# Inverse roots of two layer norms: logarithm, exponential and Newton steps against one GpSimd power

**Profile.** How to read it: one execution, slowest core, us unless ns; L and a number is a source line. 1 busy time by engine, 2 the same in 40 slices (tenths; PEclk the granted TensorE clock), 3 DMA queues, 4 the chain that set the end, 5 groups by cost and what they waited for, 6 DMA issues and landing times.

```text
span 200.5 us, 4437 instructions
## 1 busy us (share of the span) xinstructions
PE 171.8 (86%) x1005; PEld 124.7 (62%) x1005; DVE 177.1 (88%) x1045; ACT 160.9 (80%) x579; POOL 140.9 (70%) x236
## 2 busy tenths in 40 slices
PE   2635999999999999999999999999999999999400
PEld 1314777677666777666777766667766677677200
DVE  1768349999999999999999999999999999987871
ACT  0322489899999999999999999999999999999621
POOL 4244825588888888888888888888888888876322
PEclk9999999999999999999999999999999999999975
DMA  5599876687679656666576666666531111122113
GB/s 123 127 244 228 195 211 160 184 209 203 178 213 260 176 166 170 180 184 179 139 206 172 174 178 179 182 173 177 153 97 52 50 41 38 36 81 78 54 52 105
DMA packets 70074, 30.11 MB, mean 150 GB/s; under 512 B 20000, under 2 KB 70048, under 8 KB 70048
## 3 DMA queue, kind: packets, MB, share of 16 engines
q1 hardware_dynamic: 68752, 29.44, 55.1%
q10 hardware_dynamic: 1296, 0.40, 1.1%
HBM read 21.43 MB, written 8.39 MB: 149 GB/s over the span
## 4 chain that ended last, share of the span: by engine, by line
DVE 61%; issue 12%; POOL 7%; ACT 7%; PE 3%; SPq 3%; DMA 3%; DVEq 1%; ACTq 0%; POOLq 0%
DVE z_ps L368 12%; DVE stats L384 11%; DVE e_junk L287 10%; DVE r L378 8%; DVE own_ps L391 5%; POOL o L234 4%; DVE own_ps L287 4%; ACT y L491 3%; ACT lnv L483 3%; DMA xe<-in_x 3%; DVE own_ps L341 2%; DVE var L329 2%; DVE own_ps L348 2%; SPq L160 2%; POOL u L226 1%
## 5 line engine op out<-in xcount | busy, mean ns | idle before, releaser
L234 POOL TENSOR_SCALAR o<-r,rstd,nmr 128x128 f32<-128x128 f32 x96 | 42.1, 453 | 9.7 <-DVE nmr L361 9.7
L548 PEld LDWEIGHTS sx_ps<-pT,x 128*128 128x128 f32 x256 | 32.4, 195 | 18.2 <-issue 18.2
L573 PE MATMUL z_ps<-W3c,y 128*128 128x128 f32 x256 | 37.0, 288 | 6.1 <-ACT y L463 5.8
L567 PEld LDWEIGHTS z_ps<-Wc,sx 128*128 128x128 f32 x256 | 34.1, 194 | 11.9 <-issue 11.0
L226 POOL TENSOR_TENSOR u<-x,b_bc 128x512 f32<-128x512 f32 x32 | 40.7, 1273 | 0.0
L207 POOL TENSOR_TENSOR prob<-prob,probinv 128x256 f32<-128x256 f32 x32 | 19.7, 614 | 28.2 <-DVE probinv L318 28.2
L573 PEld LDWEIGHTS z_ps<-W3c,y 128*128 128x128 f32 x256 | 31.0, 191 | 12.6 <-ACT y L463 12.4
L368 DVE SCALAR_TENSOR_TENSOR z_ps<-z_ps,rstd,g_bc 128x128 f32<-128x128 f32 x128 | 36.3, 352 | 1.2
L287 DVE CUSTOM_DVE_ANT_0 e_junk<-xe,own_ps 128x128 f32<-128x128 f32 x128 | 33.5, 302 | 3.0 <-DMA xe<-in_x 3.0
L548 PE MATMUL sx_ps<-pT,x 128*128 128x128 f32 x256 | 34.7, 280 | 1.1 <-ACT pT L444 1.1
L471 ACT ACTIVATE sq_junk<-z_ps 128x128 f32<-128x128 f32 x128 | 33.7, 278 | 1.6 <-PE z_ps L573 1.4
(11 more groups left out here) (61 smaller groups left out, 248.0 us busy)
## 6 DMA issues: line engine op xcount, KB each, us to landing
xe<-in_x SPq DMA_DIRECT2D x64, 128.0 KB, 3.3
x<-in_x SPq DMA_DIRECT2D x32, 256.0 KB, 3.5
out<-o SPq DMA_DIRECT2D x32, 256.0 KB, 2.3
adj<-in_adj SPq DMA_DIRECT2D x64, 64.0 KB, 2.8
W_sb<-in_L_gnn_W ACTq DMA_DIRECT2D x3, 64.0 KB, 2.9
W_sb<-in_L_gnn_W SPq DMA_DIRECT2D x1, 64.0 KB, 2.4
b_bc<-in_L_gnn_b ACTq DMA_DIRECT2D x1, 64.0 KB, 4.2
b_bc<-in_L_gnn_ln_b ACTq DMA_DIRECT2D x1, 64.0 KB, 4.3
```

What stands on the lines that cost most here:

```text
L234: last = pool.tensor_scalar(o[g % RING][:, s, :], r[g % 4][:, s, :], rstd[(g + 1) % 4][:, 1, s:s + 1], nmr[g % 4][:, s:s + 1], op0=ALU.mul ...
L548: last = T.matmul(sx_ps[:, s * P:(s + 1) * P], xt[g % RING][:, s, :], pT[g % 2][:, s, :, :].rearrange("p t i -> p (t i)"), start=True, sto ...
L567: T.matmul(z_ps[g % 3][:, s, :], sx[g % 2][:, s * P:(s + 1) * P], Wc[:, :], start=False, stop=False)
L573: last = T.matmul(z_ps[g % 3][:, s, :], y2[g % 2][:, s * P:(s + 1) * P], W3c[:, :], start=False, stop=s == TG - 1)
```

**Timings so far.**

| | us |
|---|---|
| median of 3 runs | 203.84 (202.42 to 204.94) |
| profiled execution, its own time | 202.27 |
| span of the profile | 200.5 |

**Task.**

```python
def _layernorm(x, axis=-1, eps=1e-05):
    m = jnp.mean(x, axis=axis, keepdims=True)
    v = jnp.var(x, axis=axis, keepdims=True)
    return (x - m) / jnp.sqrt(v + eps)

# h = x (8, 2048, 128); adj (8, 2048, 2048); k = 64; all f32
    Wh = h @ W
    Whc = Wh.reshape(B, C, k, Fd)                       # C = 32 blocks of 64 nodes
    e = leaky(jnp.squeeze(Whc @ a, -1), 0.2)
    blocks = (the 64x64 diagonal blocks of adj)
    scores = softmax(blocks * e[..., :, None], axis=-1)
    out = jnp.einsum('bcij,bcjf->bcif', scores, Whc)
    y = leaky(out @ W1 + b1, 0.01)
    y = leaky(y @ W2 + b2, 0.01)
    y = y @ W3 + b3
    z = y + out
    z = (z - mean(z)) / jnp.sqrt(var(z) + 1e-5) * ln_g + ln_b
result = _layernorm(x + z)
```

**Modification.** Both inverse roots of a group become one GpSimd instruction, (v + eps) to the power -0.5. The sums of squares and the mean and variance of bn_aggr are written to one SBUF tile with four buffers; GpSimd adds eps, takes the power, and makes nmr = -mean * rstd in two steps. Gone are two logarithms and an exponential on ScalarE, and on VectorE the copy of the first variance, the second variance plus eps, three Newton steps and the product for nmr. Of o, GpSimd makes two tiles and ScalarE two. The order of steps in the loops of all four engines is changed too.

```diff
@@ -56,7 +56,6 @@
         wmean = sb("wmean", [P, 4])
         ident, ones_f = sb("ident", [P, P]), sb("ones_f", [P, P])
         ones = sb("ones", [P, P], bf16)
-        eps = sb("eps", [P, 1])
         b3_hi, b3_mid = (sb(f"b3_{n}", [P, F], bf16) for n in ("hi", "mid"))
         b3_rest, b3_rest2 = sb("b3_rest", [P, F]), sb("b3_rest2", [P, F])
         b3_rows = sb("b3_rows", [P, F], bf16)
@@ -79,11 +78,13 @@
         y1 = [sb(f"y1_{i}", [P, ROWS]) for i in range(2)]
         y2 = [sb(f"y2_{i}", [P, ROWS]) for i in range(2)]
         sq_junk = sb("sq_junk", [P, TG, F])
-        var1 = [sb(f"var1_{i}", [P, TG]) for i in range(2)]
-        var2 = [sb(f"var2_{i}", [P, TG]) for i in range(2)]
-        lnv, y0 = ([sb(f"{n}{i}", [P, 2, TG]) for i in range(2)] for n in ("lnv", "y0_"))
-        rstd = [sb(f"rstd{i}", [P, 2, TG]) for i in range(4)]
-        nmr = [sb(f"nmr{i}", [P, TG]) for i in range(4)]
+        rstd = [sb(f"rstd{i}", [P, 2, TG]) for i in range(RING)]
+        var = [sb(f"var{i}", [P, 2, TG]) for i in range(2)]
+        minus_half = sb("minus_half", [P, 2, TG])
+
+        stat = [sb(f"stat{i}", [P, 2, TG, 2]) for i in range(4)]
+        mr = [sb(f"mr{i}", [P, TG]) for i in range(2)]
+        nmr = [sb(f"nmr{i}", [P, TG]) for i in range(RING)]
         u = [sb(f"u{i}", [P, TG, F]) for i in range(4)]
         r = [sb(f"r{i}", [P, TG, F]) for i in range(4)]
         stats = [sb(f"stats{i}", [P, TG, 6]) for i in range(2)]
@@ -97,12 +98,6 @@
         wa_ps = own_ps[:, 0:F]
         small = lambda at, n: [own_ps[:, at + n * i:at + n * (i + 1)] for i in range(2)]
         e_ps = small(128, TG)
-        stat_ps = small(144, 4 * TG)
-        half_ps = small(176, 2 * TG)
-        corr_ps = small(192, 2 * TG)
-        pair = lambda v: v.rearrange("p (k s) -> p k s", k=2)
-        stat = lambda g, j: stat_ps[g % 2].rearrange("p (k s j) -> p k s j", k=2, j=2)[:, :, :, j]
-
         wa_loaded, w_loaded, b_loaded = sem("wa_loaded"), sem("w_loaded"), sem("b_loaded")
         b3_loaded = sem("b3_loaded")
         const_made, W_turned, WT_made, a_wide_made = sem("const_made"), sem("W_turned"), sem("WT_made"), sem("a_wide_made")
@@ -119,9 +114,7 @@
         transposed, pT_made = sem("transposed"), sem("pT_made")
         sx_done, sx_made, l1_done, y1_made = sem("sx_done"), sem("sx_made"), sem("l1_done"), sem("y1_made")
         l2_done, y2_made, z_done = sem("l2_done"), sem("y2_made"), sem("z_done")
-        var1_made, var1_copied, ln1_made = sem("var1_made"), sem("var1_copied"), sem("ln1_made")
-        var2_made, ln2_made = sem("var2_made"), sem("ln2_made")
-        y0_made, half_made, corr_made, rstd_made = sem("y0_made"), sem("half_made"), sem("corr_made"), sem("rstd_made")
+        var1_made, var_made, rstd_made, mr_made = sem("var1_made"), sem("var_made"), sem("rstd_made"), sem("mr_made")
         nmr_made = sem("nmr_made")
         t_made, u_made, r_made, stats_made, mv_made = sem("t_made"), sem("u_made"), sem("r_made"), sem("stats_made"), sem("mv_made")
         o_pool_made, o_act_made = sem("o_pool_made"), sem("o_act_made")
@@ -197,7 +190,7 @@
                                base=0, pattern=[[-1, P]], channel_multiplier=1).then_inc(const_made, 1)
             pool.memset(ones[:, :], 1.0).then_inc(const_made, 1)
             pool.memset(b3_rows[:, :], 0.0).then_inc(const_made, 1)
-            pool.memset(eps[:, :], EPS).then_inc(const_made, 1)
+            pool.memset(minus_half[:, :, :], -0.5).then_inc(const_made, 1)
             for i in range(2):
                 pool.memset(pT[i][:, :, :, :], 0.0).then_inc(const_made, 1)
 
@@ -226,24 +219,58 @@
                     pool.tensor_tensor(u[g % 4][:, :, :], xt[g % RING][:, :, :], each_tile(b_bc),
                                        ALU.add).then_inc(u_made, 1)
 
+
+            def norms(g):
+                return slice(0 if real(g) else 1, 2 if real(g - 1) else 1)
+
+            def variances(g):
+                if real(g) or real(g - 1):
+                    k = norms(g)
+                    wait(pool, var1_made, min(g, GROUPS - 1))
+                    wait(pool, mv_made, g - 1)
+                    pool.tensor_scalar(var[g % 2][:, k, :], stat[g % 4][:, k, :, 1], EPS, None,
+                                       op0=ALU.add).then_inc(var_made, 1)
+
+            def roots(g):
+                if real(g) or real(g - 1):
+                    k = norms(g)
+                    wait(pool, var_made, g)
+                    wait(pool, t_made, g - RING)
+                    wait(pool, o_act_made, g - 1 - RING)
+                    pool.tensor_tensor(rstd[g % RING][:, k, :], var[g % 2][:, k, :], minus_half[:, k, :],
+                                       ALU.pow).then_inc(rstd_made, 1)
+
+            def mean_times_rstd(g):
+                if real(g):
+                    wait(pool, rstd_made, g + 1)
+                    wait(pool, mv_made, g)
+                    pool.tensor_tensor(mr[g % 2][:, :], stat[(g + 1) % 4][:, 1, :, 0], rstd[(g + 1) % RING][:, 1, :],
+                                       ALU.mult).then_inc(mr_made, 1)
+                    wait(pool, mr_made, g)
+                    wait(pool, o_act_made, g - RING)
+                    pool.tensor_scalar(nmr[g % RING][:, :], mr[g % 2][:, :], -1.0, None, op0=ALU.mult).then_inc(nmr_made, 1)
+
             def normalised(g):
                 if real(g):
                     wait(pool, nmr_made, g)
                     wait_dma(pool, stored, g - RING)
-                    for s in range(TG - 1):
+                    for s in range(TG // 2):
                         last = pool.tensor_scalar(o[g % RING][:, s, :], r[g % 4][:, s, :],
-                                                  rstd[(g + 1) % 4][:, 1, s:s + 1], nmr[g % 4][:, s:s + 1],
+                                                  rstd[(g + 1) % RING][:, 1, s:s + 1], nmr[g % RING][:, s:s + 1],
                                                   op0=ALU.mult, op1=ALU.add)
                     last.then_inc(o_pool_made, 1)
 
             for n in range(FIRST, LAST):
+                mean_times_rstd(n - 3)
+                normalised(n - 3)
+                probabilities(n + 1)
+                if n == 1:
+                    pool.wait_ge(b_loaded, 32)
+                residual(n - 1)
                 shifted_scores(n + 2)
-                normalised(n - 4)
-                if n == 0:
-                    pool.wait_ge(b_loaded, 32)
-                residual(n)
+                variances(n - 1)
+                roots(n - 1)
                 scores(n + 3)
-                probabilities(n + 2)
 
         @block.vector
         def _(dve):
@@ -317,56 +344,12 @@
                     wait(dve, sum_made, g)
                     V.reciprocal(pinv[g % 2][:, :], psum_[g % 2][:, :]).then_inc(inv_made, 1)
 
-
-            def first_variance(g):
-                if real(g):
-                    wait(dve, var1_made, g)
-                    V.tensor_copy(stat(g, 1)[:, 0, :], var1[g % 2][:, :]).then_inc(var1_copied, 1)
-
-            def second_variance(g):
-                if real(g):
-                    wait(dve, mv_made, g)
-                    V.tensor_scalar(var2[g % 2][:, :], stat(g + 1, 1)[:, 1, :], EPS, None,
-                                    op0=ALU.add).then_inc(var2_made, 1)
-
-            def norms(g):
-                return slice(0 if real(g) else 1, 2 if real(g - 1) else 1)
-
-            def newton_1(g):
-                if real(g) or real(g - 1):
-                    k = norms(g)
-                    wait(dve, y0_made, g)
-                    wait(dve, var1_copied, min(g, GROUPS - 1))
-                    wait(dve, mv_made, g - 1)
-                    V.scalar_tensor_tensor(pair(half_ps[g % 2])[:, k, :], stat(g, 1)[:, k, :], EPS,
-                                           y0[g % 2][:, k, :], op0=ALU.add, op1=ALU.mult).then_inc(half_made, 1)
-
-            def newton_2(g):
-                if real(g) or real(g - 1):
-                    k = norms(g)
-                    wait(dve, half_made, g)
-                    V.scalar_tensor_tensor(pair(corr_ps[g % 2])[:, k, :], pair(half_ps[g % 2])[:, k, :], -0.5,
-                                           y0[g % 2][:, k, :], op0=ALU.mult, op1=ALU.mult).then_inc(corr_made, 1)
-
-            def newton_3(g):
-                if real(g) or real(g - 1):
-                    k = norms(g)
-                    wait(dve, corr_made, g)
-                    V.scalar_tensor_tensor(rstd[g % 4][:, k, :], pair(corr_ps[g % 2])[:, k, :], 1.5,
-                                           y0[g % 2][:, k, :], op0=ALU.add, op1=ALU.mult).then_inc(rstd_made, 1)
-
-            def mean_times_rstd(g):
-                if real(g):
-                    wait(dve, rstd_made, g + 1)
-                    V.scalar_tensor_tensor(nmr[g % 4][:, :], stat(g + 1, 0)[:, 1, :], -1.0, rstd[(g + 1) % 4][:, 1, :],
-                                           op0=ALU.mult, op1=ALU.mult).then_inc(nmr_made, 1)
-
             def scaled_z(g):
```

(63 more changed lines are left out.)

**Effect.** New time over old: 1.162, so slower.

The changed kernel takes 236.49 us (median of 4 runs, 236.25 to 236.87) against 203.51 us for the kernel before in the same measurement: a ratio of 1.162, 95% interval 1.154 to 1.169. It is 33 us slower.

The account below looks back on a forecast made before the run. It took a loop between VectorE and GpSimd, about 5.1 us a group, as the bound: 5.08 us, 0.21 less over 32 groups, is 6.7 us, so about 197 us with start and drain unchanged; range 187 to 210.

Parts of the forecast that it names:

- The term that failed: GpSimd's power on 128x8, which no row prices: guessed at 0.3 to 0.5 us a group.
- A second term: The three other small instructions added on GpSimd: 0.1 to 0.15 us each.
- the forecast gain: Whole kernel: 0.21 us less a group over 32 groups, 6.7 us in all.
- The sum itself: GpSimd's work a group, after giving up one tile of o and getting four small instructions: 4.8 to 5.0 us.
- TensorE's limit: TensorE alone would allow a group of about 4.8 us.
- The rival that was named: Power of 1 us or more: GpSimd bounds at about 5.6 us a group, near 213 us; slower by over 2%: 0.26.
- a loop between VectorE and GpSimd: From leaky scores through GpSimd's steps and ScalarE's exponential back to the sums: about 5.1 us a group with handovers.
- VectorE was rightly read as relieved: VectorE: six small instructions gone save about 0.65 us a group, about 0.2 comes back; it would allow some 4.9.
- ScalarE's net load: ScalarE loses three small steps and gains one tile of o: no net load.

**Why the prediction was wrong.**

**The main cause.** The kernel became 33 us slower (203.51 to 236.49 us) because the power on 128x8 holds GpSimd for 1.67 us in each group, and GpSimd then has 6.52 us of work and small gaps a group, where a group took 5.29 us before. With that one instruction made a subtraction on the same operands (the output is then wrong, the waits are the same), and everything else of the change kept, the kernel took 192.82 us (0.948 of before) and a group 5.09 us.

**The term that failed.** The prediction gave the power 0.3 to 0.5 us, a guess, as no row of the kernel before had one; it took 1.67 us. The guess was nearer the cost of GpSimd's simple instructions, where small size means little time: a subtraction on the same 128x8 operands took 0.21 us. The power costs 0.16 us for each element in a partition and about 0.4 us besides (1.04 us for 128x4, 1.67 for 128x8). The trace of the changed kernel has 1273 ns for an addition on 128x512, at most 2.5 ns an element; the power's 160 ns an element is more than 60 times that. The Trainium skill, GPSIMD Engine Reference, section 3.1 (Elementwise, side-by-side cycle accounting), has 4497 ns for a tensor_tensor add of 2048 elements, which makes 2.2 ns an element, an estimate. For the addition the trace is near it; the power's 160 ns show that a figure for an add does not carry over to the power.

**A second term, smaller, but enough to use up the forecast gain.** The other three small instructions on GpSimd were put at 0.1 to 0.15 us each. They take 0.20 to 0.24 us, and about 0.1 us passes before an instruction that waits for the one just ahead, so they cost 0.32, 0.29 and 0.35 us from start to start: 0.96 us a group instead of 0.3 to 0.45. Take the 5.09 us with the subtraction, in which GpSimd was full, less its 0.21, plus a power of 0.4 us: 5.28 us, the time of the kernel before. So the power that was guessed, 0.3 to 0.5 us, would by this sum have ended between 0.1 us a group gained and 0.1 lost. The break-even price of the power was about 0.4 us, an estimate.

**The sum itself.** The prediction put GpSimd's work at 4.8 to 5.0 us a group, which does not come out of its terms: 4.4 less 0.45, plus three instructions of 0.1 to 0.15, plus a power of 0.3 to 0.5, is 4.55 to 4.9 us. Without any power the work measured 4.88 us, small gaps included (5.09 less 0.21). TensorE's limit, put at about 4.8 us a group, was low too: in the kernel before it was busy for 76.95 of the 80 us between 60 and 140 us, which is 5.09 of each 5.29 us, and with the subtraction for all 5.09 (its ends are modelled). Little more than 0.2 us a group was to be had there even from a power that cost next to nothing.

**The rival that was named** said that at 1 us or more GpSimd becomes the bound, at 5.6 us a group and 213 us. Its mechanism is what happened, at 6.5 us a group. Its condition got too little weight: an operation without a price in any row was given a narrow range (187 to 210 us) and a chance of 0.26 for slower, though each 0.1 us of it costs 3.2 us in 32 groups once GpSimd is full.

**What else it said of the new order.** The forecast of 5.08 us a group and a gain came close to the kernel with the subtraction (5.09 us), but that is luck: the 5.08 was taken from a loop between VectorE and GpSimd of about 5.1 us, which no run isolates, and with the subtraction GpSimd's own instructions already fill the 5.09 us without a wait. VectorE was rightly read as relieved, by some 0.45 us a group or 14 us in all: it was busy for 177.1 us before, 164.4 after and 161.8 with the subtraction. In the changed kernel what it saved turned into waiting for GpSimd, 40.5 us in all before the scaling of z.

**Occupancy, not latency.** The trace names the wait of VectorE for rstd, which looks like a power too late on the path from the squares to the scaling. When a cheap instruction gave rstd first and the power ran behind it into a tile that nobody reads, that wait all but vanished (5.8 us of it left in the whole run), yet the kernel took 239.19 us and a group 6.69 us; VectorE then waited before its maxima and sums instead. So the power's place on the path from the squares to the scaling matters little; its time on a full engine is the loss.

**Half of o on ScalarE.** The prediction called ScalarE's net load unchanged. The measured load even fell a little: ScalarE was busy for 160.9 us before, 156.5 in the changed kernel and 152.9 with the subtraction. In the change the second tile can't be seen by itself; done alone in the kernel before, it made that 1.4% slower (206.23 us against 203.46), and GpSimd's freed time went into waits for VectorE. In the change, the logarithms and the exponential that were removed make room for it. The Trainium skill, ScalarE: Activation LUTs, section "Step-by-step: what each stage is for", says that ScalarE's throughput is the same for every function. The rows of the kernel before are in keeping with it: 206 ns for the second logarithm on 128x4 and 209 ns for the exponential on 128x8. With the logarithm of the first variance (288 ns, also on 128x4, its eps read from a tile) that is 0.70 us a group. The three Newton instructions on VectorE (168, 174 and 198 ns) add 0.54 us, so the old way had 1.24 us spread over two engines, against 1.67 us on one.

**What to carry to other kernels.**

Before moving small work to an engine with spare time, price each instruction from a row of that operation on that engine; where there is none, work out the break-even price first and make the range as wide as the ignorance. A cheap stand-in for the operation, on the same operands and with the same waits, splits the cost of the operation from the cost of the new order in one run. When the idle time points at a wait for one result, look whether the engine that makes it is full: here an earlier result changed nothing then, and only less work did.

**What the runs showed of the hardware.**

- A power on GpSimd: 1.04 us for 128x4 and 1.67 us for 128x8 f32, against 0.21 us for a subtraction on 128x8.
- The size of small GpSimd instructions hardly shows: 0.20 us for 128x4 and 0.21 for 128x8 with two tensor inputs, 0.24 for 128x4 and 128x8 with a constant. A start that depends on the instruction just ahead comes 0.08 to 0.1 us after its end; the residual's addition starts 0.04 us before the recorded end of the product ahead, on which it does not depend.
- Durations of small VectorE instructions overstate what leaving them out saves: the six that went lasted 32 us in all, and VectorE's busy time fell by 12.7 us (15.3 with the subtraction). The order of its steps changed too, so how much of the rest is overlap with neighbours is not shown.
